# Weight matrices stored by partition, in memory and in their buffers

## The edit

In the arrays that the kernel is given, the weights are laid out anew by the host. Each half of a matrix (512 output columns of K, V, Q or w_out over all 8 blocks of rows; 4 blocks of rows by 1,024 columns of w_cproj) is 128 rows of 4,096 float32: one row of 16 KB for each partition. A load is one such block, and lands as one run of 4,096 bf16 in each partition. Before, one partition's part of a load was 8 separate pieces of 512 elements for K and V, 8 of 1,024 for Q and w_out, and 4 of 1,024 for w_cproj. In the K, V, Q and w_out buffers the halves now lie one after the other, so the matmuls' addresses change; the wc buffers keep their layout. Q and w_out are now loaded in two halves each, and the first matmul that uses them waits for both. The same matmuls run in the same order.

```diff
-    wqkvT = dram_in("wqkvT", (DM, 3 * DM))
+    wqkvT = dram_in("wqkvT", (6 * 128, 4096))
-    woutT = dram_in("woutT", (DM, DM))
+    woutT = dram_in("woutT", (2 * 128, 4096))
-    wcT = dram_in("wcT", (16384, DM))
+    wcT = dram_in("wcT", (2 * NG * 128, 4096))
...
             def proj(k, w, b, i, jj):
                 for db in range(DB):
-                    c = db * 1024 + (2 * i + jj) * 128
+                    c = (i // 2) * 4096 + db * 512 + (2 * (i % 2) + jj) * 128
...
-                        t.wait_ge(S["dwq"], 16)
+                        t.wait_ge(S["dwq"], 32)
...
-                             wv_bf[:, db * 1024 + oh * 512:db * 1024 + oh * 512 + 512],
+                             wv_bf[:, oh * 4096 + db * 512:oh * 4096 + db * 512 + 512],
...
-                        t.wait_ge(S["dwo"], 16)
+                        t.wait_ge(S["dwo"], 32)
...
-                             wout_bf[:, db * 1024 + oh * 512:db * 1024 + oh * 512 + 512],
+                             wout_bf[:, oh * 4096 + db * 512:oh * 4096 + db * 512 + 512],
...
+            def whalf(w, dr, k, j):
+                return (w[:, j * 4096:j * 4096 + 4096],
+                        AP(dr, k * 128 * 4096, [[4096, 128], [1, 4096]]))
             for j in range(2):
-                g.dma_start(AP(wk_bf, j * 512, [[DB * 1024, 128], [1024, 8], [1, 512]]),
-                            AP(wqkvT, 1024 + j * 512, [[3072, 128], [128 * 3072, 8], [1, 512]])
-                            ).then_inc(S["dwk%d" % j], 16)
+                g.dma_start(*whalf(wk_bf, wqkvT, 2 + j, j)).then_inc(S["dwk%d" % j], 16)
...
-                g.dma_start(AP(wv_bf, j * 512, [[DB * 1024, 128], [1024, 8], [1, 512]]),
-                            AP(wqkvT, 2048 + j * 512, [[3072, 128], [128 * 3072, 8], [1, 512]])
-                            ).then_inc(S["dwv%d" % j], 16)
+                g.dma_start(*whalf(wv_bf, wqkvT, 4 + j, j)).then_inc(S["dwv%d" % j], 16)
...
-            dst, src = wpart(wq_bf, 0, 0, 8)
-            g.dma_start(dst, src).then_inc(S["dwq"], 16)
-            g.dma_start(AP(wout_bf, 0, [[DB * 1024, 128], [1024, 8], [1, 1024]]),
-                        AP(woutT, 0, [[1024, 128], [128 * 1024, 8], [1, 1024]])
-                        ).then_inc(S["dwo"], 16)
+            for j in range(2):
+                g.dma_start(*whalf(wq_bf, wqkvT, j, j)).then_inc(S["dwq"], 16)
+            for j in range(2):
+                g.dma_start(*whalf(wout_bf, woutT, j, j)).then_inc(S["dwo"], 16)
             def wc_load(grp):
                 for h in range(2):
-                    g.dma_start(AP(wcb[grp % 2], h * 4096, [[8 * 1024, 128], [1024, 4], [1, 1024]]),
-                                AP(wcT, (2 * grp + h) * 512 * 1024,
-                                   [[1024, 128], [128 * 1024, 4], [1, 1024]])
+                    g.dma_start(*whalf(wcb[grp % 2], wcT, 2 * grp + h, h)
                                 ).then_inc(S["dwc%d%d" % (grp % 2, h)], 16)
...
+    def halves(w):
+        return np.ascontiguousarray(np.asarray(w, np.float32).reshape(-1, 512, 8, 128)
+                                    .transpose(0, 3, 2, 1).reshape(-1, 4096))
-    wcT = np.ascontiguousarray(np.asarray(L0_ffn_w_cproj, np.float32).T)
+    wcT = np.ascontiguousarray(np.asarray(L0_ffn_w_cproj, np.float32).reshape(DM, 2 * NG, 4, 128)
+                               .transpose(1, 3, 2, 0).reshape(-1, 4096))
```

More of the change, by code:

```diff
@@ L1698, in gpsimd_program @@
         def gpsimd_program(g):
-            def wpart(w, col, db0, ndb):
-                return (AP(w, db0 * 1024, [[DB * 1024, 128], [1024, ndb], [1, 1024]]),
-                        AP(wqkvT, db0 * 128 * 3072 + col, [[3072, 128], [128 * 3072, ndb], [1, 1024]]))
+            def whalf(w, dr, k, j):
+                return (w[:, j * 4096:j * 4096 + 4096],
+                        AP(dr, k * 128 * 4096, [[4096, 128], [1, 4096]]))
             g.dma_start(eye_bf[:, :], c_eye[:, :]).then_inc(S["deye"], 16)
             for j in range(2):
-                g.dma_start(AP(wk_bf, j * 512, [[DB * 1024, 128], [1024, 8], [1, 512]]),
-                            AP(wqkvT, 1024 + j * 512, [[3072, 128], [128 * 3072, 8], [1, 512]])
-                            ).then_inc(S["dwk%d" % j], 16)
+                g.dma_start(*whalf(wk_bf, wqkvT, 2 + j, j)).then_inc(S["dwk%d" % j], 16)
             for sbuf, dr in ((sel2_bf, c_sel2), (omega_bf, omega_bd)):
@@ L1800, in stage_inputs @@
     x = np.ascontiguousarray(np.asarray(L0_attn_x, dtype=np.float32))
-    wqkvT = np.ascontiguousarray(np.asarray(L0_attn_w_qkv, np.float32).T)
+    def halves(w):
+        return np.ascontiguousarray(np.asarray(w, np.float32).reshape(-1, 512, 8, 128)
+                                    .transpose(0, 3, 2, 1).reshape(-1, 4096))
+    wqkvT = halves(L0_attn_w_qkv)
     bqkv = np.asarray(L0_attn_b_qkv, np.float32)
@@ L1805, in stage_inputs @@
         [bqkv[2048:], np.asarray(L0_attn_b_out, np.float32)]).reshape(1, 2 * DM))
-    woutT = np.ascontiguousarray(np.asarray(L0_attn_w_out, np.float32).T)
+    woutT = halves(L0_attn_w_out)
     om = np.asarray(L0_attn_omega, np.float32).transpose(1, 2, 0, 3).reshape(16, 64, 64)
```

## What the kernel has to compute

```python
qkv = layernorm(x) @ w_qkv.T + b_qkv              # w_qkv (3072, 1024)
q, k, v = split(qkv)                              # 16 heads of 64
qf, kf = features(q), features(k)                 # 64 random features per head
ctx = (qf . cumsum(kf x v)) / (qf . cumsum(kf))
x = x + layernorm(ctx @ w_out.T + b_out)          # w_out (1024, 1024)
h = gelu(rails(layernorm(x)))                     # 16384 features per token
x = x + layernorm(h @ w_cproj.T)                  # w_cproj (1024, 16384)
```

## Baseline

| what | value |
|---|---|
| time, median of 3 runs | 1546.61 us (1546.14 to 1548.85) |
| profiled execution: its own time, span of its slowest core | 1545.68 us, 1544.1 us |
| spans of the 8 cores | 1534.8 to 1544.1 us |
| TensorE busy (matmuls) | 1452.2 us, 94% |
| VectorE, ScalarE, GpSimd busy | 757.2, 684.7, 63.3 us |
| DMA, software queue | 31440 packets, 69.51 MB, 22.8% of 16 engines |
| DMA, hardware queue | 15010 packets, 43.02 MB, 8.2% of 16 engines |

### One profiled run, no edit

How to read it: one execution, slowest core, us unless ns; L and a number is a source line. 1 busy time by engine, 2 the same in 40 slices (tenths; PEclk the granted TensorE clock), 3 DMA queues, 4 the chain that set the end, 5 groups by cost and what they waited for, 6 DMA issues and landing times.

```text
span 1544.1 us, 26629 instructions; the slowest of 8 cores (1534.8 to 1544.1 us)
## 1 busy us (share of the span) xinstructions
PE 1452.2 (94%) x9724; PEld 744.5 (48%) x9864; DVE 757.2 (49%) x1170; ACT 684.7 (44%) x1058; POOL 63.3 (4%) x103
## 2 busy tenths in 40 slices
PE   3999989999999968999999999999999999999997
PEld 3566665566666533444444444444444444444443
DVE  4456636777777675733333333333333333333676
ACT  2677776776677725532222222222222222222446
POOL 2000000000000101100000000000000000000000
PEclk9999999999999988999999999999999999999999
DMA  9911101322321653516033033033032032032344
GB/s 184 174 61 56 56 28 42 110 88 72 104 97 56 119 167 143 188 55 109 1 55 55 1 55 55 1 55 55 0 55 48 8 55 41 14 55 35 95 144 164
DMA packets 46574, 114.23 MB, mean 74 GB/s; under 512 B 4177, under 2 KB 8401, under 8 KB 46417
## 3 DMA queue, kind: packets, MB, share of 16 engines
q0 software_dynamic: 31440, 69.51, 22.8%
q1 hardware_dynamic: 15010, 43.02, 8.2%
HBM read 129.59 MB, written 26.21 MB: 101 GB/s over the span
## 4 chain that ended last, share of the span: by engine, by line
PE 84%; ACT 4%; issue 4%; DVE 3%; DMA 2%; DVEq 2%; ACTq 1%; POOL 0%; POOLq 0%
PE psB L824 54%; PE psP L361 10%; PE psP L403 6%; PE psP L542 3%; PE psZ L798 3%; PE psPt L333 2%; DMA wk_bf<-wqkvT 2%; PE psP L407 1%; PE psF L429 1%; DMA xt<-x_own 1%; PE psS L480 1%; PE psP L546 1%; ACTq L1353 1%; DVEq L971 1%; ACT zQ L1312 0%
## 5 line engine op out<-in xcount | busy, mean ns | idle before, releaser
L824 PE MATMUL psB<-wc,h 128*128 128x512 bf16 x4003 | 901.8, 380 | 7.1 <-issue 3.2
L824 PEld LDWEIGHTS psB<-wc,h 128*128 128x128 bf16 x4096 | 390.4, 98 | 482.1 <-issue 32.8
L1268 DVE TENSOR_TENSOR oacc<-oacc,psB 128x1024 f32<-128x1024 f32 x236 | 288.2, 1221 | 519.1 <-PE psB L824 519.1
L1442 ACT ACTIVATE h<-psZ 128x1024 bf16<-128x1024 f32 x128 | 130.9, 1023 | 620.7 <-PE psZ L798 620.7
L361 PE MATMUL psP<-xT,wk_bf 128*128 128x256 bf16 x1024 | 128.7, 278 | 12.5 <-DMA wk_bf<-wqkvT 8.4
L403 PE MATMUL psP<-wv_bf,xT 128*128 128x512 bf16 x487 | 127.2, 385 | 4.3 <-ACT va L1389 1.7
L1443 ACT ACTIVATE h<-psZ 128x1024 bf16<-128x1024 f32 x128 | 130.3, 1018 | 0.0
L361 PEld LDWEIGHTS psP<-xT,wk_bf 128*128 128x128 bf16 x1024 | 98.7, 100 | 29.5 <-issue 16.9
L1312 ACT ACTIVATE zK<-psP,bqkv_sb 128x256 bf16<-128x256 f32 x128 | 53.4, 469 | 41.4 <-PE psP L361 41.1
L542 PE MATMUL psP<-wout_bf,ctxT 128*128 128x512 bf16 x234 | 61.9, 386 | 8.2 <-ACT zQ L1312 5.3
L361 PE MATMUL psP<-xT,wq_bf 128*128 128x256 bf16 x512 | 63.1, 272 | 4.4 <-DVE ctx L974 1.7
(11 more groups left out here) (147 smaller groups left out, 1098.4 us busy)
## 6 DMA issues: line engine op xcount, KB each, us to landing
wc<-wcT POOLq DMA_DIRECT2D x32, 1024.0 KB, 13.3
xl<-x_carry SPq DMA_DIRECT2D x16, 512.0 KB, 5.0
xl<-x_own SPq DMA_DIRECT2D x16, 512.0 KB, 3.7
ao_dr<-ao SPq DMA_DIRECT2D x32, 256.0 KB, 2.2
ai<-ao_dr POOLq DMA_DIRECT2D x16, 512.0 KB, 4.9
xt<-x_own POOLq DMA_DIRECT2D x16, 512.0 KB, 4.5
x_dr<-xt POOLq DMA_DIRECT2D x16, 512.0 KB, 3.0
y_out<-oacc SPq DMA_DIRECT2D x15, 512.0 KB, 3.2
```

The costliest lines, as they stand in the source:

```text
L824: m = t.matmul(psB[:, c:c + 512], hb[st % 3][:, cc * 512 + tt * 128:cc * 512 + tt * 128 + 128], wcb[grp % 2][:, cc * 1024 + oh * 512:cc * ...
L1268: v.tensor_tensor(acc, acc, part, op=ALU.add).then_inc(S["v_oa"], 1)
L1442: a.activation(hb[st % 3][:, b * 2048:b * 2048 + 1024], psZ[:, 0:1024], AF.Gelu).then_inc(S["a_g1"], 1)
```

## Expected

TensorE was taken to bound the kernel, at 94% of the span, with DMA the limit in the first 90 us. About 5 us of K waiting go, about one returns: 1546.6 - 4 = 1542.6, called 1542.8 us, range 1538 to 1549.

## Measured

The kernel needs nearly the same time, 0.38% more.

The changed kernel is slower: ratio 1.0038 to the kernel before, with a 95% interval of 1.0026 to 1.0051, that is 5.9 us of 1546.4. Four of the eight executions of the changed kernel ran with four of their cores at a lower clock (1611 to 1737 us) and are left out of this and every later ratio; the other four took 1552.57 to 1553.04 us. The profiled execution took 1552.57 us with a span of 1550.8 us. The page describes core 4, where before it described core 0.

What follows compares the result with a forecast made beforehand.

Steps and rivals of the forecast that it cites:

- TensorE waits 8.4 us for the K weights, 6.8 of it for the second half: At the start: the only place the change can act, TensorE waiting 8.4 us for both K halves, 6.8 for the second.
- A half of the K weights costs 5.3 us of the engines instead of 8.1, and the second half lands 5.5 us earlier: K loads at the start: 128 packets of 8 KB replace 1,024 of 1 KB, at 50 ns per packet plus 76 ns per KB.
- Of the 8.4 us of waiting for the K weights about 5 go: TensorE at the start: the earlier second K half removes about 5 us of the 8.4 us wait.
- About one comes back, because the layernorm chain keeps its pace: After the K wait: about 1 us is lost again, as the next transposes already wait 3.9 us for VectorE's xT copies.
- Every later weight load is hidden, so cheaper ones buy nothing: V, Q, output projection and FFN loads: no such wait in the first 60 us, FFN loads land in 13.2 us; gain nothing.
- The strongest way to the other side: Start: long weight packets hold engines before x packets, x tiles about 5 us later, about 1551 us; slower by over 0.2%: 0.13.

## Afterwards

### Why the prediction was wrong

The prediction was 1542.8 us, 4 us faster, from loads of the K weights that come sooner. The kernel became 0.38% slower, 5.9 us.

The main cause is this: in the first 30 us the weights (issued by GpSimd) and the x tiles (issued by SyncE) share the 16 DMA engines, and the two queues take turns packet by packet. From 16 to 19 us of the changed kernel 64 packets of weights and 64 of the other queue started; before, it was 197 and 159. A packet of weights now takes 0.83 us instead of 0.12, so the other queue gets its turn less often. The second pair of x tiles arrives 6 to 7 us later (25.5 and 29.1 us instead of 19.2 and 21.8). ScalarE works in program order and has the layernorm of these tiles ahead of its copies of K out of TensorE's output banks, so the banks stay full and TensorE stands still for 8.0 us. With the K and V loads alone changed, the kernel took 0.24% more, 3.7 us, with the same wait. The first two w_cproj groups, whose loads run beside the stores of the attention output, cost about 2 us more. With long packets only in the 28 loads that share the engines with nothing urgent, the kernel took 0.9997 times the time before.

Point by point:

- *TensorE waits 8.4 us for the K weights, 6.8 of it for the second half.* The sum of the waits is right, the reading is not. In the timeline of before, 6.80 us are the wait for the first half and 1.61 us for the second.
- *A half of the K weights costs 5.3 us of the engines instead of 8.1, and the second half lands 5.5 us earlier.* Right in direction, too large in size. By the records of packets a half costs 6.6 us instead of 7.6, 13% less where the estimate had 35%. The two packet sizes that it was drawn from (1.33 and 1.99 KB) were far from 8 KB. The second half landed at 22.3 us instead of 25.5, 3.2 us earlier, and the first at 15.9 instead of 16.4 (medians of the eight cores).
- *Of the 8.4 us of waiting for the K weights about 5 go.* Nearly right in number: 8.4 became 3.9 us in the cores of the two pages, 7.8 became 4.3 in the median core. In part this is luck, since it was reckoned from a wait that lay elsewhere and a gain that was too large.
- *About one comes back, because the layernorm chain keeps its pace.* This step failed. The delay of the x tiles stood in the sum at nothing, and it was 6 to 7 us. VectorE's wait for x tiles grew from 11.8 to 19.5 us, and TensorE got a new wait of 8.0 us for ScalarE. The 11.8 us stood in the trace of before: the chain was already starved by its DMA, on engines over 90% busy, and I put the gain of one queue in the sum without the loss of the other.
- *Every later weight load is hidden, so cheaper ones buy nothing.* Right that they bought nothing, but wrong as a statement that they are harmless. The rows behind it end at 60 us, before the Q, output and w_cproj weights are used. The loads of the first two w_cproj groups delay the stores of the attention output; ScalarE waits 5.8 us for them where it waited for none. With only these four loads in short packets, the wait fell to 1.0 us, and the stretch from first to last output projection by 2.6 us, back to that of before.
- *The strongest way to the other side: long packets hold an engine before each x packet, the x tiles come 5 us later, about 1551 us.* This is what happened, with tiles 6 to 7 us late. The mechanism was named and given too small a chance (slower by over 0.2%: 0.13). One detail was wrong: the first pair, behind TensorE's 11 us wait, is issued ahead of the weights and did not move (7.75 against 8.05 us). It was the second pair that was late.

That the queues share by turns and not by bytes rests on the counts of packets and on one run. In the changed kernel the 64 packets of the other queue were constants of 4 to 64 bytes against 8 KB each. With SyncE's four constants, 19.5 KB together, taken off the x queue and all long packets kept, 44 packets of weights and 46 of x tiles started from 16 to 19 us, the fourth x tile came 3.2 us earlier, and the kernel took 0.21% more than before instead of 0.38%. This agrees with the Trainium skill, page "DMA: Bandwidth & Descriptors", section "Queues, rings and completion order", which says that each DMA engine goes round the queues that have work and switches only when a packet is done. The page's packet can be a bundle of several descriptors; whether the packets that the profile counts are the same thing no run here shows. One case is less clean: with the K and V weights in short packets from rows with gaps, 1.3 to 1.9 packets of weights started for one of the other queue in the same 3 us.

Packet length was not changed by itself in the run with K and V alone: the order of the rows in memory and the places in the buffers changed with it. The new places cost nothing that shows: from the first V matmul to the first output projection both kernels take 210.5 us within 0.1. The order of the rows may matter. With K and V in short packets, but from rows with gaps and in the new places, the x tiles came most of the way back (21.8 and 24.2 us), yet the second K half came 3 us later than before and the kernel was still 0.33% slow. How much of the 3.7 us is packet length alone is therefore open.

The parts do not add. With K, V and the first two groups exactly as before, a third place came out: the Q and output weights delayed an x tile at 78 us, and the kernel was still 0.24% slow. In the full change this place costs nothing, probably because the late start covers it. So undoing a part gave back less than that part costs alone.

The Trainium skill, page "DMA: Bandwidth & Descriptors", section "Rules for kernel authors", advises to coalesce small transfers into a large one. None of the loads that the change touches is under 1 MB; what the runs show is that longer pieces inside a load of the same size made it 9 to 13% cheaper, and the kernel slower.

### What to carry to other kernels

Where two queues share busy DMA engines, lengthening the packets of one delays the other: before you do it, look in the trace for waits on the other queue's transfers (here VectorE's 11.8 us for x tiles), count both queues' packets in a stretch where both have work, and put the delay in the sum. Long pieces were free here where the load had the engines to itself. Do not stretch a cost per packet from sizes near each other to one four times as large. To find the places, keep the change for one phase at a time, and restore the old addresses exactly: a copy with gaps had the same packets and let TensorE begin the second K half 3 us later.

### What the runs showed of the hardware that was not expected

- Two queues with work start their packets nearly one for one, whatever their sizes: 64 of 8 KB to 64 of 4 to 64 bytes, 44 of 8 KB to 46 of 4 KB, and 197 of mostly 1 KB to 159 of mostly 4 KB (16 to 19 us of three kernels).
- A transfer of 4 bytes for each of 128 partitions landed 19.7 us after its issue beside the long packets and 10.7 us beside the short ones (medians of the eight cores: 19.6 and 8.6).
- A packet of weights of 8 KB (as it lands) took 0.83 us on average at the start, where x tiles and constants ran beside it, and up to 0.73 us in the FFN, where it had the engines to itself.
- Two loads of 1,024 packets of 1 KB each, the same data read from rows with gaps (4 KB from piece to piece, 32 KB from partition to partition) and from the old rows (1.5 MB from piece to piece, 12 KB from partition to partition), let TensorE begin the second half at 28.8 and 25.7 us. The places in the buffer differed too. Why is open; nothing was run on it.
